# Merging LayerNorm, the transposition of its result and the query and key projections into one loop

## The diff under test

The separate first stage, its barrier and the trip through DRAM are gone. Each row block is normalised and turned by TensorE in eight 128x128 transposes, which ScalarE copies into `xn1_fm`. After every fourth block the query projection of those 512 columns is issued, and the key projection of the 512 columns before. The loading and casting of the query and key weights is cut into 32 half-row steps, four in each of the first eight blocks. Value and output weights are loaded after the last key projection. The calls of `drain_wq` between the projections go from 20 + 20 steps to 6. For room in SBUF the staging buffers shrink: `Wstg` 4 to 3, `Wmk` 4 to 2, `wabs` 2 to 1, `Wst32` from 2048 to 1024 columns; the loads run ahead by 3 steps instead of 4.

```diff
-    Wstg = [sbuf(segWQ, f"Wstg{i}", [128, 512], F32) for i in range(4)]
-    Wmk = [sbuf(segWQ, f"Wmk{i}", [128, 512], BF16) for i in range(4)]
-    wabs = [sbuf(segWQ, f"wabs{i}", [128, 512], F32) for i in range(2)]
+    Wstg = [sbuf(segWQ, f"Wstg{i}", [128, 512], F32) for i in range(3)]
+    Wmk = [sbuf(segWQ, f"Wmk{i}", [128, 512], BF16) for i in range(2)]
+    wabs = [sbuf(segWQ, f"wabs{i}", [128, 512], F32) for i in range(1)]
...
-            _wq_advance_loads(i + 4)
+            _wq_advance_loads(i + 3)
...
-    for c in range(NT):
-        ...
-        p.run("sxn", lambda e, c=c, i=i: e.dma_start(
-            out=scr_xn[c * 128:(c + 1) * 128, :], in_=xn1c[i][:]),
-            reads=[xnb], writes=[buf("scr_xn")])
-        drain_wq(6)
-    p.flush()
-    segA.close()
-    p.barrier()
...
-        for ec in range(NE):
-            p.run("strx", lambda e, ec=ec: e.dma_start_transpose(
-                out=xn1_fm[:, ec * S:(ec + 1) * S],
-                in_=scr_xn[:, ec * 128:(ec + 1) * 128]),
-                reads=[buf("scr_xn")], writes=[buf("xn1_fm")])
...
-        proj_fm(Wbuf[0], wb0, bqs, "bqs", SCALE_QK, Q_fm, buf("Q_fm"))
-        drain_wq(20)
-        load_w(w_d["wvT"], "swl0", wb0, Wbuf[0])
-        proj_fm(Wbuf[1], wb1, bks, "bks", None, K_fm, buf("K_fm"))
-        drain_wq(20)
-        load_w(w_d["woT"], "swl1", wb1, Wbuf[1])
+        for c in range(NT):
+            i = c % 2
+            xb, xnb = buf(f"x_sb{i}"), buf(f"xn1c{i}")
+            p.run(f"sx{i}", lambda e, c=c, i=i: e.dma_start(
+                out=x_sb[i][:], in_=x_d[c * 128:(c + 1) * 128, :]), writes=[xb])
+            bm = emit_ln(xb, x_sb[i][:], i)
+            ...
+            for ic in range(NE):
+                tb = buf(f"psX{ic % 2}")
+                tok = p.run("pe", lambda e, ic=ic, i=i: e.transpose(
+                    psX[ic % 2][:, :], xn1c[i][:, ic * 128:(ic + 1) * 128],
+                    eye_bf[:, :]),
+                    reads=[xnb, buf("eye_bf")], writes=[tb])
+                tb.wtok = tok
+                p.run("act", lambda e, ic=ic, c=c: e.copy(
+                    out=xn1_fm[:, ic * S + c * 128: ic * S + c * 128 + 128],
+                    in_=psX[ic % 2][:, :]),
+                    reads=[tb], writes=[buf("xn1_fm")])
+            for _ in range(4):
+                if wl_thunks:
+                    wl_thunks.pop(0)()
+            drain_wq(6)
+            if c % 4 == 3:
+                t4 = c // 4
+                proj_fm(Wbuf[0], wb0, bqs, "bqs", SCALE_QK, Q_fm,
+                        buf("Q_fm"), t4)
+                if t4 >= 1:
+                    proj_fm(Wbuf[1], wb1, bks, "bks", None, K_fm,
+                            buf("K_fm"), t4 - 1)
+        proj_fm(Wbuf[1], wb1, bks, "bks", None, K_fm, buf("K_fm"), 3)
+        drain_wq(6)
+        _wl_build(w_d["wvT"], wb0, Wbuf[0])
+        _wl_build(w_d["woT"], wb1, Wbuf[1])
+        for fn in wl_thunks:
+            fn()
```

More of the change, by code:

```diff
@@ L296, in _build @@
     wq_thunks = []
+    _wq_lseq = [0]
     def _wq_build():
@@ L306, in _wq_build, with loadA @@
                 "dve", lambda e: e.memset(wacc[:], 0.0), writes=[buf("wacc")])))
-            def loadA(j, ic, sub, dram=dram):
-                jj = j % 4
+            def loadA(j, ic, sub, jj, dram=dram):
                 stg = buf(f"Wstg{jj}")
@@ L314, in loadA, with passA @@
                     writes=[stg])
-            def passA(j, ic, sub, dram=dram):
-                jj = j % 4
-                ja = j % 2
+            def passA(j, ic, sub, jj, dram=dram):
+                ja = 0
                 stg = buf(f"Wstg{jj}")
@@ L328, in _wq_build @@
             for j, (ic, sub) in enumerate(slices):
-                wq_thunks.append((1, lambda j=j, ic=ic, sub=sub, f=loadA: f(j, ic, sub),
-                                  lambda j=j, ic=ic, sub=sub, f=passA: f(j, ic, sub)))
+                sl = _wq_lseq[0] % 3
+                _wq_lseq[0] += 1
+                wq_thunks.append((1, lambda j=j, ic=ic, sub=sub, sl=sl, f=loadA: f(j, ic, sub, sl),
+                                  lambda j=j, ic=ic, sub=sub, sl=sl, f=passA: f(j, ic, sub, sl)))
             def mid(wi=wi, nelem=nelem):
@@ L375, in _wq_build, with loadB @@
             wq_thunks.append((0, mid))
-            def loadB(j, ic, sub, dram=dram):
-                jj = j % 4
+            def loadB(j, ic, sub, jj, dram=dram):
                 stg = buf(f"Wstg{jj}")
@@ L383, in loadB, with passB @@
                     writes=[stg])
-            def passB(j, ic, sub, dram=dram, nm=nm, wi=wi):
-                jj = j % 4
+            def passB(j, ic, sub, jj, dram=dram, nm=nm, wi=wi):
+                js = j % 2
                 stg = buf(f"Wstg{jj}")
-                p.run("dve", lambda e, jj=jj, wi=wi: e.tensor_scalar(
-                    out=Wmk[jj][:], in0=Wstg[jj][:],
+                p.run("dve", lambda e, jj=jj, js=js, wi=wi: e.tensor_scalar(
+                    out=Wmk[js][:], in0=Wstg[jj][:],
@@ L390, in passB @@
                     scalar1=cthr[:, wi:wi + 1], scalar2=-1.0,
                     op0=ALU.is_gt, op1=ALU.mult),
[L392 to L397, removed]
@@ L398, in passB @@
-                p.run(f"swt{jj}", lambda e, ic=ic, sub=sub, jj=jj, nm=nm: e.dma_start(
+                    reads=[stg, buf("cthr")], writes=[buf(f"Wmk{js}")])
+                p.run("dve", lambda e, jj=jj, js=js, wi=wi: e.scalar_tensor_tensor(
+                    out=Wmk[js][:], in0=Wstg[jj][:], scalar=ncthr[:, wi:wi + 1],
+                    in1=Wmk[js][:], op0=ALU.is_lt, op1=ALU.add),
+                    reads=[stg, buf("ncthr"), buf(f"Wmk{js}")],
+                    writes=[buf(f"Wmk{js}")])
@@ L399, in passB @@
+                p.run(f"swt{js}", lambda e, ic=ic, sub=sub, js=js, nm=nm: e.dma_start(
                     out=scr_t[nm][ic * 128:(ic + 1) * 128,
-                                  sub * 512:(sub + 1) * 512], in_=Wmk[jj][:]),
-                    reads=[buf(f"Wmk{jj}")], writes=[buf("scr_t" + nm)])
+                                  sub * 512:(sub + 1) * 512], in_=Wmk[js][:]),
+                    reads=[buf(f"Wmk{js}")], writes=[buf("scr_t" + nm)])
             for j, (ic, sub) in enumerate(slices):
-                wq_thunks.append((1, lambda j=j, ic=ic, sub=sub, f=loadB: f(j, ic, sub),
-                                  lambda j=j, ic=ic, sub=sub, f=passB: f(j, ic, sub)))
+                sl = _wq_lseq[0] % 3
@@ L407, in _build @@
+                _wq_lseq[0] += 1
+                wq_thunks.append((1, lambda j=j, ic=ic, sub=sub, sl=sl, f=loadB: f(j, ic, sub, sl),
+                                  lambda j=j, ic=ic, sub=sub, sl=sl, f=passB: f(j, ic, sub, sl)))
     _wq_build()
@@ L429, in drain_wq @@
             k -= 1
-    segA = ExitStack()
-    xn1c = [sbuf(segA, f"xn1c{i}", [128, E], BF16) for i in range(2)]
-    for c in range(NT):
[L434 to L442, removed]
-        p.run("sxn", lambda e, c=c, i=i: e.dma_start(
-            out=scr_xn[c * 128:(c + 1) * 128, :], in_=xn1c[i][:]),
-            reads=[xnb], writes=[buf("scr_xn")])
-        drain_wq(6)
-    p.flush()
-    segA.close()
-    p.barrier()
     with ExitStack() as segB:
@@ L458, in _build @@
         xn1_fm = sbuf(segB1, "xn1_fm", [128, NE * S], BF16)
-        for ec in range(NE):
-            p.run("strx", lambda e, ec=ec: e.dma_start_transpose(
-                out=xn1_fm[:, ec * S:(ec + 1) * S],
-                in_=scr_xn[:, ec * 128:(ec + 1) * 128]),
-                reads=[buf("scr_xn")], writes=[buf("xn1_fm")])
-        segWL = ExitStack()
[L467 to L480, removed]
@@ L482, in _build @@
-        wb0, wb1 = buf("Wbuf0"), buf("Wbuf1")
-        load_w(w_d["wqT"], "swl0", wb0, Wbuf[0])
-        load_w(w_d["wkT"], "swl1", wb1, Wbuf[1])
-        def proj_fm(wbuf, wb, bias_sb, bias_pref, scale, out_sb, out_buf):
-            for oc in range(NE):
[L488 to L512, removed]
@@ L514, in _build @@
-        proj_fm(Wbuf[0], wb0, bqs, "bqs", SCALE_QK, Q_fm, buf("Q_fm"))
-        drain_wq(20)
-        load_w(w_d["wvT"], "swl0", wb0, Wbuf[0])
-        proj_fm(Wbuf[1], wb1, bks, "bks", None, K_fm, buf("K_fm"))
-        drain_wq(20)
-        load_w(w_d["woT"], "swl1", wb1, Wbuf[1])
+        xn1c = [sbuf(segB1, f"xn1c{i}", [128, E], BF16) for i in range(2)]
+        psX = [segB1.enter_context(nc.psum_tensor(f"psX{i}", [128, 128], BF16))
+               for i in range(2)]
+        segWL = ExitStack()
@@ new lines, in _build, with _wl_build, fn @@
+        Wst32 = sbuf(segWL, "Wst32", [128, 1024], F32)
+        wb0, wb1 = buf("Wbuf0"), buf("Wbuf1")
+        wl_thunks = []
+        def _wl_build(dram, wb, wbuf):
+            for hq in range(16):
+                h, q = hq // 2, hq % 2
+                hh = hq % 2
+                def fn(h=h, q=q, hh=hh, dram=dram, wb=wb, wbuf=wbuf):
+                    sh = buf(f"Wst32h{hh}")
+                    p.run(f"swl{hh}", lambda e, h=h, q=q, hh=hh, dram=dram: e.dma_start(
```

(55 more changed lines are left out.)

## What the kernel has to compute

```
# per batch entry: x [2048, 1024]
h = layernorm(x)
q, k, v = h @ Wq.T + bq, h @ Wk.T + bk, h @ Wv.T + bv
scores = q @ k.T / 32                        # [2048, 2048]
attn = softmax(scores kept at its 32 largest per row, else -inf)
x = x + (attn @ v) @ Wo.T + bo
# feed-forward, inner width 4096, ternary weights, 8-bit activations
wq(w) = clip(round(w / m), -1, 1) * m        # m = mean(abs(w)) of the whole matrix
aq(x) = clip(round(x * s), -128, 127) / s    # s = 127 / max(abs(x)) of the row
h = layernorm(x)
g = silu(aq(h) @ wq(w_gate).T) * (aq(h) @ wq(w_up).T)
x = x + aq(g) @ wq(w_down).T
```

## Baseline

| | |
|---|---|
| time, median of 2 runs | 3092.46 us (3076.74 to 3108.18) |
| profiled execution, its own time | 3095.65 us |
| its span, slowest core (core 4) | 3094.0 us |
| spans of the 8 cores | 3050.7 to 3094.0 us |
| granted TensorE clock by core | 0.754 to 0.763 |
| TensorE matmul busy | 1326.1 us (43%) |
| VectorE busy | 1267.8 us (41%) |
| ScalarE busy | 480.8 us (16%) |
| GpSimd busy | 285.3 us (9%) |

### Its profile

One profiled execution on the slowest core, in us unless ns is written; L12 is line 12 of the kernel. 1 busy time (PEld: TensorE's weight loads), 2 busy tenths in 40 slices (PEclk: granted clock), 3 DMA queues, 4 the chain that ended last, 5 costly groups with the idle time before them and its releaser, 6 DMA issues. The chain is left out here.

```text
span 3094.0 us, 22468 instructions; the slowest of 8 cores (3050.7 to 3094.0 us)
## 1 busy us (share of the span) xinstructions
PE 1326.1 (43%) x5851; PEld 610.5 (20%) x5952; DVE 1267.8 (41%) x1562; ACT 480.8 (16%) x831; POOL 285.3 (9%) x272
## 2 busy tenths in 40 slices
PE   0000458623434435344252169191469237913416
PEld 0000123201212213212021024040124113401102
DVE  1134144305676754644677513722532253226201
ACT  2210201232222233332222011010002000100000
POOL 5410000270000021311000000000000000000000
PEclk9999968766767657676675679595679678957658
DMA  5536423551223222221232454243555355435516
GB/s 140 153 109 163 146 76 92 173 156 50 78 79 107 72 92 72 72 72 48 92 118 81 125 166 141 82 142 93 171 168 162 96 174 190 142 96 170 178 39 217
DMA packets 312762, 370.66 MB, mean 120 GB/s; under 512 B 118073, under 2 KB 208188, under 8 KB 312636
## 3 DMA queue, kind: packets, MB, share of 16 engines
q1 hardware_dynamic: 257900, 234.95, 27.1%
q10 hardware_dynamic: 47104, 109.06, 10.6%
q0 software_dynamic: 7632, 25.22, 2.2%
HBM read 276.91 MB, written 67.11 MB: 111 GB/s over the span
## 5 line engine op out<-in xcount | busy, mean ns | idle before, releaser
L934 PE MATMUL psF<-Wbuf,k_fm 128*128 128x512 bf16 x1003 | 249.6, 410 | 495.1 <-DMA k_fm<-scr_kh 348.7
L324 POOL TENSOR_TENSOR wacc<-wacc,wabs 128x512 f32<-128x512 f32 x192 | 242.5, 1263 | 1120.8 <-DMA scr_tu<-Wmk 379.0
L849 PE MATMUL psF<-Wbuf,xq_fm 128*128 128x512 bf16 x1007 | 246.4, 386 | 81.5 <-DVE h_grp L863 68.0
L839 PE MATMUL psF<-Wbuf,xq_fm 128*128 128x512 bf16 x1000 | 243.0, 383 | 88.8 <-DMA Wbuf<-scr_tg 87.4
L863 DVE SCALAR_TENSOR_TENSOR h_grp<-psF,sclu,sg_sb 128x512 f32<-128x512 f32 x128 | 96.0, 751 | 388.8 <-PE psF L849 388.8
L492 PE MATMUL psA<-xn_fm,Wbuf 128*128 128x512 bf16 x250 | 73.4, 442 | 398.2 <-ACT Wbuf L476 355.1
L934 PEld LDWEIGHTS psF<-Wbuf,k_fm 128*128 128x128 bf16 x1024 | 105.1, 104 | 639.6 <-issue 539.4
L859 ACT ACTIVATE sg_sb<-psF,sclg 128x512 f32<-128x512 f32 x128 | 87.9, 687 | 821.3 <-PE psF L839 744.8
L655 PE MATMUL psT<-eye_bf,P_sb 128*128 128x128 bf16 x256 | 63.4, 259 | 300.3 <-ACT P_sb L637 229.4
L283 DVE SCALAR_TENSOR_TENSOR kq<-h_grp,qr 128x2048 bf16<-128x2048 f32 x32 | 73.4, 2293 | 236.1 <-DMA scr_kh<-kq 232.7
L320 ACT ACTIVATE wabs<-Wstg 128x512 f32<-128x512 f32 x192 | 118.1, 627 | 272.2 <-POOL wacc L324 114.8
(11 more groups left out here) (107 smaller groups left out, 1560.6 us busy)
## 6 DMA issues: line engine op xcount, KB each, us to landing
Wbuf<-scr_td ACTq DMA_DIRECT2D x32, 2048.0 KB, 10.8
Wstg<-wgT SPq DMA_DIRECT2D x128, 256.0 KB, 3.7
Wstg<-wuT SPq DMA_DIRECT2D x128, 256.0 KB, 3.3
Wstg<-wdT SPq DMA_DIRECT2D x128, 256.0 KB, 3.2
Wbuf<-scr_tg SPq DMA_DIRECT2D x32, 1024.0 KB, 5.5
Wbuf<-scr_tu SPq DMA_DIRECT2D x32, 1024.0 KB, 7.3
x_sb<-x ACTq DMA_DIRECT2D x32, 512.0 KB, 5.0
scr_kh<-kq POOLq DMA_DIRECT2D x32, 512.0 KB, 3.6
```

The lines of the kernel that those rows point to most:

```text
L324: p.run("pool", lambda e, ja=ja: e.tensor_tensor(out=wacc[:], in0=wacc[:], in1=wabs[ja][:], op=ALU.add), reads=[buf(f"wabs{ja}"), buf("wac ...
L839: tok = p.run("pe", lambda e, ic=ic, c=c, bg=bg, goff=goff: e.matmul(bg[:, :], xq_fm[:, ic * S + c * 128: ic * S + c * 128 + 128], Wbuf[0] ...
L849: tok = p.run("pe", lambda e, ic=ic, c=c, bu=bu, goff=goff: e.matmul(bu[:, :], xq_fm[:, ic * S + c * 128: ic * S + c * 128 + 128], Wbuf[1] ...
L934: tok = p.run("pe", lambda e, cc=cc, oh=oh, jc=jc, ic=ic, bi=bi, ib=ib, wdst=wdst: e.matmul(psF[bi][:, :], k_fm[:, ic * 512 + cc * 128: ic ...
```

## Forecast, written ahead of the run

The prediction took the in-order queues of ScalarE and VectorE as the limit, not TensorE or a transfer. Its terms, 40 + 80 + 20 (attention) - 10 = +130 us, gave 3220 us, range 3120 to 3320.

## Measured

Run time went up by 7.7%.

The kernel after takes 3317.6 us (median of 11 runs, 3304.9 to 3343.8) against 3080.7 us (median of 10, 3069.8 to 3108.2) for the kernel before: a ratio of 1.077, 95% interval 1.073 to 1.081, or about 237 us more.

The account below looks back on a forecast made before the run.

Parts of the forecast that it names:

- its sum: Whole kernel: 40 + 80 + 20 (attention) - 10 = +130 us.
- 33 slices at 2.5 us: After attention: 33 slices of w_down left in the queue, everything else stopped, +80 us.
- The windows of the kernel before, read between two projections: Two stretches of 20 us with TensorE idle hold 33 VectorE instructions, so about 2.4 us a slice.
- the attention stage: Attention: fewer VectorE slices return perhaps 30 us, more absolute sums take that back; entered in the total as +20 us.
- priced a slice at 2.05 us: One wabs buffer: 0.63 + 1.26 us plus a handoff, 2.05 us for 1.41 us; 4 us more per block of absolute sums.
- VectorE's lighter load: Under attention: fewer VectorE slices return perhaps 30 us, taken back by more absolute sums with ScalarE held by GpSimd.
- The front: Start to value projection: blocks 445 us, projections 100 us, serial value weights about 30 us; 575 us instead of 533, +40.
- that stage up to 10 us shorter: Value projection: ends perhaps 10 us earlier relative to its start.
- The blocks with weight loads: Early row blocks: transposes, copies, weight loads and casts add an estimated 10 us; about 31 us eight times.
- The statement that VectorE, emptying the projections' banks, cannot start the next LayerNorm: Between blocks: query and key projections get only some 40 us of overlap, so 100 us on top.
- The way to a faster kernel that the forecast named: Projections hide fully under the scan, value projection at 440 us, attention gains 35 us of VectorE: 3045 us, 1.5% faster.

## Looking back

### Why the prediction was right in direction and short in size

It forecast 3220 us, range 3120 to 3320, slower with a chance of 0.78. Measured were 3317.6 us, inside the range by 2 us, which is luck, as the runs of the kernel after spread over 39 us: +237 us where its sum said +130.

**The main cause of the loss is the single `wabs` buffer.** ScalarE writes the absolute values of a weight slice and GpSimd adds them up. With two buffers slices start 1.41 us apart; with one they start 2.24 us apart, and ScalarE stands still for 1.61 us of it where it stood still for 0.78 us, slice after slice. Over 192 slices that is 0.83 x 192 = 159 us of ScalarE's queue (an estimate), and in that queue stand also LayerNorm's square roots, softmax's exponentials, the copies from PSUM and the x loads. A second `wabs` alone brought the kernel after from 3317.6 to 3188.4 us, 129 us of the 237. All the staging buffers back brought it to 3147.3 us, 170 us, and with four `Wmk` but one `wabs` it stayed at 3312.4 us. The kernel before with those small buffers and nothing else changed took 3245.6 us against 3077.8 us. That one buffer can cost so much because LayerNorm and softmax wait behind it is read from the waits: under attention VectorE's waits for ScalarE's square roots and exponentials grew with ScalarE's waits for GpSimd (33.8 to 123.2 us).

This is what the Trainium skill, Perfetto Trace Analysis, section "Optimization Strategy", calls consistent bubbles: the same gap repeating "can mean there isn't enough SBUF/PSUM for the next tile to be allocated". By that rule, the trace agrees on the cause: the gap is 1.61 us each time with one buffer and 0.78 us with two. The Trainium skill speaks there of the engine that should be saturated; here it was ScalarE, busy for 16% of the span.

**The second cause is displaced work.** Fewer steps of the weight queue run before attention, so 46 ternary slices instead of 12 are left after it, with TensorE idle. That stage grew from 88 to 168 us. The forecast counted 33 slices at 2.5 us, +80 us; measured were 34 more than before and +79 us. The windows of the kernel before, read between two projections, gave this price, and it held.

But these 79 us are not the net loss, because the same steps cost about as much where they stood before. With 34 steps put back ahead of the value projection, the drain after attention got 78 us shorter and the first scores came 88 us later; with the full buffers it was 74 and 75 us. The whole gain was 40 us with the small buffers (3277.1 us) and 46 us with the full ones (3101.3 us for 3147.3 us), and it came out of attention, 60 and 41 us shorter.

**The step that failed is the attention stage.** The forecast gave it +20 us, by setting the 30 ternary slices fewer on VectorE against more absolute sums, each with ScalarE held by GpSimd. It measured +140 us. It had priced a slice at 2.05 us (busy times and a small handoff; measured 2.24), and applied the longer pitch in full only ahead of attention. Under attention it counted the added slices, but not that the 64 that already lay there are stretched too. The small buffers cost that stage 83 us even with its slices unchanged (the kernel before with small buffers: 1077 us for 994 us), and 106 us in the kernel after (1134 us for 1028 us), which has 93 of them. The pitch alone, 0.83 us a slice, is 53 and 77 us of that (an estimate), and the second `wabs` alone returned 68 of the 106 us. The rest goes with the other small buffers. With the buffers restored, the other mix of slices and the threshold step of w_up still cost 34 us, where the forecast let VectorE's lighter load pay for them. That load is not nothing, for ScalarE and VectorE wait for each other here (ScalarE stood 183 us for VectorE's results ahead of the first exponential alone, in 7 waits), but no run showed the 30 us that it was to return.

**The front came out near the forecast, in part because two misses cancelled.** Expected were the value projection 40 us later and that stage up to 10 us shorter; measured were +29 us and -2 us. The blocks with weight loads, expected at 31 us, took 28.7 to 33 us; the next, expected at 25 us, took 23.4 us without a projection. On core 7 the last key projection ended at 513 us, where the sum had 545 us, and the value projection followed 46 us later, where it had 30 us. Under the value projection the forecast had no term for the slower slices: with the buffers restored that stage took 152 us, 31 us less than before, so the small buffers cost it 29 us and the rest of the change gave as much back. The buffers also cost 51 us ahead of the value projection, which came at 491 us with them restored. The statement that VectorE, emptying the projections' banks, cannot start the next LayerNorm is seen in the kernel after (timeline of VectorE, end of a key projection):

```profile
257.33 0.75 DVE L488 TENSOR_SCALAR K_fm<-psA,bks 128x512 bf16<-128x512 f32 x1 [1.35 <-PE psA L478]
259.43 0.75 DVE L488 TENSOR_SCALAR K_fm<-psB,bks 128x512 bf16<-128x512 f32 x1 [1.35 <-PE psB L478]
260.10 0.68 DVE L255 BATCH_NORM_STATS2 bnst<-x_sb 128x6 f32<-128x512 f32 x1
```

The x block had been requested at 240.6 us, and LayerNorm began only when the last bank was emptied.

**Where the gain of the merge went.** The trip through DRAM is gone, but eight blocks now take some 30 us instead of 17 us (24 to 31 us with all staging buffers back), and the projections run mostly between blocks and not under them. With full buffers and the same 136 queue steps ahead of the value projection as before, attention still started 23 us later and the kernel took 3101.3 us, ratio 1.0075. The way to a faster kernel that the forecast named, projections hidden fully under the blocks of LayerNorm and 3045 us, did not happen even then.

### What to carry to other kernels

Before taking a buffer from a background job to make room, first see whether the room is needed at all, as here it was not, and then find the engine that the job shares with the main chain: one buffer between two engines makes them take turns, and the hold lands on everything behind it in that in-order queue. Price the pitch change over all the passes of the buffer, not only over those where the code was edited. When work moves out of one stage, count the steps of the queue to see where the remainder ends; a remainder behind the last overlap is paid in full, and what it costs net is that less the price of the steps where they stood before.

### What the runs showed that was not expected

Handing one `wabs` back and forth costs 2.24 us a slice while its two instructions last 0.63 and 1.26 us, so 0.35 us go into the two handoffs together.

The mean granted clock of TensorE fell from about 0.76 to 0.70, but the feed-forward network took no longer (1277.9 us for 1288.9 us). The windows tell why the mean misleads (length, busy time and instructions of PE, PEld, DVE, ACT and POOL, granted clock, DMA share, GB/s). In the kernel before, core 4:

```profile
250.00:300.00 50.00, 0.00 (x0) 0.00 (x0) 22.51 (x39) 0.59 (x2) 0.00 (x0) 1.00 0.60 161
300.00:350.00 50.00, 0.00 (x0) 0.00 (x0) 0.00 (x0) 7.62 (x7) 0.00 (x0) 1.00 0.55 138
```

and after, core 7:

```profile
100.00:150.00 50.00, 22.05 (x80) 8.73 (x80) 9.74 (x17) 15.75 (x36) 11.37 (x9) 0.76 0.30 95
150.00:200.00 50.00, 3.96 (x16) 1.66 (x16) 5.15 (x10) 13.97 (x33) 11.34 (x9) 0.50 0.34 110
```

A TensorE that has not yet been used counts with 1.00 (2.4 GHz) for 355 us in the mean of the kernel before, and the first 100 us of the kernel after, with 24 transposes in them, count with 1.00 too. After its first bursts it stands at 0.50 (1.2 GHz) in a window in which it is busy for 4 of 50 us. Without these first stretches the means would be about 0.72 and 0.69 (an estimate from core 4's 0.756 over 3094 us and core 7's 0.701 over 3330 us), so they account for somewhat under half of the fall. The rest fits the longer stretches in which TensorE waits at 0.50, such as the drain. The query and key matmuls have the same median in both kernels, 437 ns, so the lower mean looks like an effect of the waits and not a cause of the loss.
